# A pipeline over 32 images: one written order and bank table for each filling and each draining step, and another steady order

## The diff under test

`plan` and `run_steps` take the order and the table of each of the seven filling and seven draining steps from a tuple, so these 14 are written one by one, on TensorE, ScalarE, VectorE and GpSimd; the steady step keeps one order and table, both others than before. Uses of stages for which a step has no image are no longer in its tables. All arithmetic and the number of instructions of each kind stay. Two waits are added: `expert_bias` waits until the weights of the step before are drained, and `weights_copy` until the expert product of two images back has begun to be summed. The loads and stores of SyncE keep their order. Shown are parts of the tables and TensorE's orders of steps 0 to 2, of the steady steps and of the last three, and the beginning of VectorE's steady order.

```diff
@@ -52,179 +52,495 @@
     return c % 2, c // 2
 
 
-FILLING_USES = (
...
 STEADY_USES = (
-    ("A", ("scores", 0, 0), 0),
-    ("A", ("scores", 0, 1), 1),
-    ("B", ("scores_t", 0, 0), 3),
-    ("B", ("scores_t", 0, 1), 4),
-    ("A", ("keys", 0), 2),
-    ("A", ("keys", 1), 5),
-    ("P", ("attn", 0), 1),
...
+FILLING_USES = (
+    (
+        ("X", ("patches",), 3),
+        ("X", ("embed",), 2),
+    ),
+    (
+        ("X", ("patches",), 0),
+        ("E", ("norm1", 0), 2),
+        ("E", ("norm1", 1), 4),
+        ("X", ("embed",), 3),
+        ("E", ("query", 0), 4),
+        ("E", ("query", 1), 2),
+    ),
+    (
+        ("A", ("scores", 0, 0), 2),
...
 DRAINING_USES = (
-    ("T", ("router",), 0),
-    ("B", ("scores_t", 0, 0), 1),
-    ("B", ("scores_t", 0, 1), 2),
-    ("A", ("scores", 0, 0), 5),
...
-        for stage, name, bank in FILLING_USES if s < DEPTH else STEADY_USES if s < BATCH else DRAINING_USES:
+        for stage, name, bank in FILLING_USES[s] if s < DEPTH else STEADY_USES if s < BATCH else DRAINING_USES[s - BATCH]:
...
-        (filling if s < DEPTH else steady if s < BATCH else draining)(Step(s))
+        (filling[s] if s < DEPTH else steady if s < BATCH else draining[s - BATCH])(Step(s))
 
...
-            run_steps(body, body, body)
+            run_steps((body,) * DEPTH, body, (body,) * DEPTH)
...
@@ -788,6 +1168,7 @@
 
             def expert_bias(S):
                 if S.runs("F"):
+                    wait_read(pe, last_use(S, "weights"))
                     if S.has("F", 1):
                         pe.wait_ge(moe_copied, S.count("F", 1, back=1))
...
+            def fill_0(S):
+                patches_turned(S)
+                embed(S)
+
+            def fill_1(S):
+                prepare(S)
+                patches_turned(S)
+                norm1_turned(S, 0)
+                norm1_turned(S, 1)
+                embed(S)
+                query(S)
+
+            def fill_2(S):
+                scores(S, 0)
+                scores(S, 1)
+                scores(S, 2)
+                patches_turned(S)
+                scores(S, 3)
+                scores(S, 4)
+                scores(S, 5)
+                scores(S, 6)
+                embed(S)
+                norm1_turned(S, 0)
+                norm1_turned(S, 1)
+                shifted_query(S)
+                query(S)
+                keys_turned(S)
...
             def steady(S):
-                expert_out(S, "R", 4)
-                expert_out(S, "R", 5)
                 attend(S, "P", 5)
                 attend(S, "P", 6)
+                scores_t(S, 0)
                 scores(S, 0)
-                scores_t(S, 0)
                 keys_turned(S)
                 attn(S, 0)
                 attn(S, 1)
                 router(S)
-                scores_t(S, 1)
                 hidden2(S, 0)
                 scores(S, 1)
+                expert_out(S, "R", 4)
+                expert_out(S, "R", 5)
                 scores(S, 2)
+                scores_t(S, 1)
                 hidden2(S, 1)
                 logits(S)
                 expert_bias(S)
+                hidden1(S, "F", 1)
+                scores(S, 3)
+                scores(S, 4)
                 attend(S, "B", 0)
-                scores(S, 3)
-                hidden1(S, "F", 1)
-                scores(S, 4)
                 expert_out(S, "F", 0)
                 expert_out(S, "F", 1)
                 attend(S, "B", 1)
                 scores(S, 5)
                 scores_t(S, 2)
                 hidden2(S, 2)
+                scores_t(S, 3)
                 hidden1(S, "F", 2)
-                scores_t(S, 3)
                 patches_turned(S)
                 norm1_turned(S, 0)
                 hidden2(S, 3)
@@ -1015,72 +1521,232 @@
                 scores(S, 6)
                 attend(S, "B", 2)
                 attend(S, "B", 3)
+                expert_out(S, "F", 2)
+                expert_out(S, "F", 3)
                 scores_t(S, 5)
                 scores_t(S, 6)
                 shifted_query(S)
                 hidden2(S, 5)
+                norm1_turned(S, 1)
+                back(S)
+                weights_turned(S)
+                norm2_turned(S)
+                attend(S, "B", 4)
+                hidden1(S, "T", 0)
+                query(S)
...
+            def drain_4(S):
+                router(S)
+                logits(S)
+                hidden1(S, "F", 1)
+                expert_out(S, "R", 4)
+                expert_out(S, "R", 5)
+                hidden2(S, 0)
+                hidden2(S, 1)
+                back(S)
+                hidden1(S, "F", 2)
+                hidden2(S, 2)
                 hidden2(S, 3)
                 hidden2(S, 4)
-                norm1_turned(S, 0)
-                back(S)
-                norm1_turned(S, 1)
-                scores_t(S, 6)
-                hidden1(S, "T", 0)
+                expert_bias(S)
+                weights_turned(S)
+                hidden2(S, 5)
                 expert_out(S, "F", 0)
                 expert_out(S, "F", 1)
-                shifted_query(S)
-                norm2_turned(S)
-                weights_turned(S)
-                hidden2(S, 5)
                 expert_out(S, "F", 2)
                 expert_out(S, "F", 3)
-                attend(S, "B", 4)
-                query(S)
-
-            run_steps(filling, steady, draining)
+                hidden1(S, "T", 0)
+
+            def drain_5(S):
+                expert_out(S, "R", 4)
+                expert_out(S, "R", 5)
+                hidden1(S, "F", 1)
+                hidden1(S, "F", 2)
+                hidden2(S, 0)
+                hidden2(S, 1)
+                hidden2(S, 2)
+                hidden2(S, 3)
+                hidden2(S, 4)
+                hidden2(S, 5)
+                expert_bias(S)
+                back(S)
+                expert_out(S, "F", 0)
+                expert_out(S, "F", 1)
+                expert_out(S, "F", 2)
+                expert_out(S, "F", 3)
+
+            def drain_6(S):
+                expert_out(S, "R", 4)
+                expert_out(S, "R", 5)
+                back(S)
+
+            run_steps((fill_0, fill_1, fill_2, fill_3, fill_4, fill_5, fill_6), steady,
+                      (drain_0, drain_1, drain_2, drain_3, drain_4, drain_5, drain_6))
 
         @block.scalar
...
@@ -1170,6 +1836,7 @@
                     u = use(S, "weights")
                     if S.has("T", 2):
                         act.wait_ge(exact_stored, 32 * S.count("T", 1, back=2))
+                        act.wait_ge(chunks_done, S.count("T", CHUNKS, 1, back=2))
                     act.activation(exact_t[:, S.side("T"), :], take_from(u)[:, 0:HALF], ACT.Copy
                                    ).then_inc(exact_ready, 1)
...
+            def steady(S):
+                total1(S)
+                row_maximum(S, 0, 0)
+                row_maximum(S, 0, 1)
+                variance1(S)
+                attn_rows(S)
                 routed_low(S)
                 row_maximum(S, 1, 0)
                 row_maximum(S, 1, 1)
+                row_maximum(S, 2, 0)
+                row_maximum(S, 2, 1)
+                scale_chunk(S, 0)
+                scale_chunk(S, 1)
                 read_logits(S)
                 route(S, 1)
-                row_maximum(S, 2, 0)
-                scale_chunk(S, 0)
+                residual(S)
+                row_maximum(S, 3, 0)
+                row_maximum(S, 3, 1)
                 route(S, 2)
-                row_maximum(S, 2, 1)
```

More of the change, by code:

```diff
@@ L148 @@
[L148 to L151, removed]
+    ("A", ("scores", 4, 0), 4),
+    ("A", ("scores", 4, 1), 1),
+    ("A", ("scores", 5, 0), 0),
+    ("A", ("scores", 5, 1), 2),
+    ("B", ("scores_t", 2, 0), 5),
+    ("B", ("scores_t", 2, 1), 3),
+    ("F", ("hidden2", 2), 4),
+    ("B", ("scores_t", 3, 0), 0),
+    ("B", ("scores_t", 3, 1), 1),
+    ("F", ("hidden1", 4), 2),
+    ("F", ("hidden1", 5), 3),
+    ("X", ("patches",), 5),
@@ L162 @@
[L162 to L170, removed]
+    ("B", ("scores_t", 5, 0), 3),
+    ("B", ("scores_t", 5, 1), 1),
+    ("B", ("scores_t", 6, 0), 4),
+    ("B", ("scores_t", 6, 1), 2),
+    ("A", ("shifted", 0), 0),
+    ("A", ("shifted", 1), 5),
+    ("F", ("hidden2", 5), 3),
+    ("E", ("norm1", 1), 2),
@@ L220 @@
[L220 to L227, removed]
+    (
+        ("T", ("router",), 4),
+        ("A", ("scores", 0, 0), 0),
+        ("A", ("scores", 0, 1), 3),
+        ("B", ("scores_t", 0, 0), 1),
+        ("B", ("scores_t", 0, 1), 2),
+        ("A", ("scores", 1, 0), 5),
+        ("A", ("scores", 1, 1), 1),
+        ("F", ("hidden1", 2), 4),
+        ("F", ("hidden1", 3), 3),
+        ("B", ("scores_t", 1, 0), 2),
+        ("B", ("scores_t", 1, 1), 0),
+        ("T", ("logits",), 5),
+        ("F", ("hidden2", 0), 1),
+        ("P", ("attn", 0), 2),
+        ("P", ("attn", 1), 3),
+        ("B", ("scores_t", 2, 0), 5),
+        ("B", ("scores_t", 2, 1), 4),
+        ("A", ("scores", 2, 0), 0),
```

(259 more changed lines are left out.)

1457 lines of the change are left out of this document (1123 added, 334 removed).

## The computation

```python
h = _L0_tok_ref(x, L0_tok_W, L0_tok_b)            # patches @ W.T + b
h = jnp.concatenate([h, txt], axis=1)             # (32, 816, 64)
h = h + attn(_layernorm(h))                       # Q, K, V with biases; softmax(Q K^T / 8) V
h = h + ffn(_layernorm(h))
# ffn: expert_logits = softmax(relu(f @ router_w1 + b1) @ router_w2 + b2)
#      top_w, top_i = top_k(expert_logits, 2); routing_weights = softmax(top_w)
#      out = sum over the two chosen of six experts (64 -> 64 -> 64 -> 64, relu) of weight * expert(f)
```

## Where the time went without the edit

| | |
|---|---|
| time, median of 3 runs | 1051.51 us (1042.42 to 1054.82) |
| the profiled execution's own time | 1046.29 us |
| its span | 1044.4 us |
| TensorE (PE) busy | 981.3 us, 94% |
| VectorE (DVE) busy | 801.3 us, 77% |
| ScalarE (ACT) busy | 525.0 us, 50% |
| GpSimd (POOL) busy | 383.9 us, 37% |
| TensorE busy in 0 to 75 us | 35.0 us |
| TensorE busy in 75 to 130 us | 52.2 us |
| TensorE busy in 400 to 800 us | 397.3 us |
| TensorE busy in 980 to 1044 us | 50.5 us |
| TensorE's waits in 0 to 80 us, the longest | 12.2 us for a load of the patch bias, 8.6 us for the first normed tokens, 4.0 us for the prepared weights |
| TensorE's granted clock, 1000 to 1020 and 1020 to 1044 us | 0.83 and 0.88 (elsewhere 1.00) |
| the copy of the expert sums (once an image) | first at 168.0 us, last at 1039.5 us |

### Its profile

One profiled execution on the slowest core, in us unless ns is written; L12 is line 12 of the kernel. 1 busy time (PEld: TensorE's weight loads), 2 busy tenths in 40 slices (PEclk: granted clock), 3 DMA queues, 4 the chain that ended last, 5 costly groups with the idle time before them and its releaser, 6 DMA issues.

```text
span 1044.4 us, 21364 instructions
## 1 busy us (share of the span) xinstructions
PE 981.3 (94%) x6490; PEld 592.9 (57%) x6490; DVE 801.3 (77%) x2216; ACT 525.0 (50%) x1217; POOL 383.9 (37%) x452
## 2 busy tenths in 40 slices
PE   2379999999999999999999999999999999999976
PEld 1255556566656666566566556665665566555542
DVE  0466887888888888788888788888887778888663
ACT  0135555555554555555545555555555556555431
POOL 2234542444344343443443344434333343342110
PEclk9999999999999999999999999999999999999988
DMA  2110033332223333332223332322233322122333
GB/s 29 17 16 9 7 58 58 64 64 62 38 47 58 66 67 64 64 64 39 43 58 66 67 64 64 64 40 43 58 66 67 63 64 52 31 49 58 80 83 73
DMA packets 158602, 56.01 MB, mean 54 GB/s; under 512 B 119963, under 2 KB 158492, under 8 KB 158492
## 3 DMA queue, kind: packets, MB, share of 16 engines
q1 hardware_dynamic: 155784, 54.37, 26.7%
q10 hardware_dynamic: 2708, 0.28, 0.2%
HBM read 47.27 MB, written 7.31 MB: 52 GB/s over the span
## 4 chain that ended last, share of the span: by engine, by line
PE 73%; DVE 9%; DMA 9%; SPq 4%; issue 2%; ACT 1%; POOL 0%; DVEq 0%; ACTq 0%; POOLq 0%
PE ps_attn L771 13%; PE work L746 12%; PE work L786 12%; PE work L734 8%; DMA spread<-share_rows 7%; PE work L757 6%; PE ps_moe L799 6%; PE work L881 2%; PE work L838 2%; DVE row_max L1560 2%; DVE scaled L1583 2%; DMA share_rows<-exact_t 2%; PE work L899 2%; PE work L924 2%; PE work L859 2%
## 5 line engine op out<-in xcount | busy, mean ns | idle before, releaser
L1560 DVE TENSOR_REDUCE row_max<-work 128x1 f32<-128x408 f32 (+1 forms) x448 | 240.3, 572 | 80.7 <-PE work L757 80.3
L1121 ACT ACTIVATE probs<-work 128x408 f32<-128x408 f32 (+1 forms) x448 | 209.3, 510 | 90.9 <-PE work L746 87.3
L771 PE MATMUL ps_attn<-probs,keys 128*64 128x408 f32 x896 | 187.2, 519 | 0.0
L786 PE MATMUL work<-act,w 128*128 128x408 f32 x384 | 168.1, 538 | 0.1
L1134 ACT ACTIVATE act<-work 128x408 f32<-128x408 f32 x192 | 95.1, 514 | 145.2 <-PE work L734 133.4
L622 POOL TENSOR_TENSOR rstd<-var,minus_half 102x8 f32<-102x8 f32 x64 | 104.7, 1636 | 153.7 <-DVE var L1448 153.5
L1583 DVE SCALAR_TENSOR_TENSOR scaled<-work,minus_b,spread 128x408 f32<-128x408 f32 x192 | 121.5, 637 | 34.9 <-PE work L786 18.5
L652 POOL TENSOR_TENSOR max_diag<-ident,minus_max 128x512 fp32r<-128x512 f32 (+2 forms) x96 | 61.0, 637 | 193.6 <-DVE minus_max L1571 193.5
L610 POOL TENSOR_TENSOR mean<-total,one_of_d 102x8 f32<-102x8 f32 x64 | 13.0, 204 | 254.6 <-DVE total L1439 254.6
L757 PE MATMUL work<-x_hi,query_hi 64*128 64x408 f32 x448 | 95.1, 441 | 9.0 <-DVE row_max L1560 4.7
L771 PEld LDWEIGHTS ps_attn<-probs,keys 128*64 128x64 f32 x896 | 54.4, 136 | 79.2 <-issue 70.8
(11 more groups left out here) (161 smaller groups left out, 1738.9 us busy)
## 6 DMA issues: line engine op xcount, KB each, us to landing
spread<-share_rows SPq DMA_DIRECT2D x128, 306.0 KB, 5.6
pixels<-in_x SPq DMA_DIRECT2D x882, 7.0 KB
out<-result SPq DMA_DIRECT2D x32, 196.0 KB
share_rows<-exact_t SPq DMA_DIRECT2D x64, 9.6 KB
h<-in_txt SPq DMA_DIRECT2D x32, 8.0 KB
out<-result SPq DMA_DIRECT2D x32, 8.0 KB
pixels<-in_x ACTq DMA_DIRECT2D x14, 7.0 KB
w<-in_L_ffn_expert_w SPq DMA_DIRECT2D x4, 48.0 KB
```

The source lines that it names most:

```text
L771: mm = pe.matmul(ps_attn[h * D:(h + 1) * D, 0:HALF], keys[:, S.side(stage), t, :], probs[:, t, h * HALF:(h + 1) * HALF], start=(t == 0), s ...
L786: pe.matmul(bank[:, 0:HALF], w2[:, chunk(c)[1], :], act1[:, c % 4, :], start=True, stop=True).then_inc(filled, 1)
L1121: act.activation(probs[0:n, t, h * HALF:(h + 1) * HALF], take_from(u)[0:n, 0:HALF], ACT.Exp, scale=SCALE).then_inc(drained[u.bank], 1)
L1560: dve.tensor_reduce(row_max[0:n, t, h:h + 1], work[u.bank][0:n, 0:HALF], AX.X, ALU.max).then_inc(drained[u.bank], 1)
```

## On the chip

Change in run time: -3.1%.

The changed kernel takes 1014.86 us (1013.16 to 1018.41) against 1051.0 us, a ratio of 0.969 with a 95% interval of 0.965 to 0.973, so it is 3.1% faster. I had forecast 1038 us and no less than 1023. Its profiled execution has a span of 1013.3 us, 31.1 us less than before.

The account below looks back on a forecast made before the run. The prediction took TensorE to bound the kernel; 2 us from the steady order, 5 from the filling and 6 from the draining steps sum to 13 us, from 1051.5 to about 1038 us, 8 times in 10 between 1023 and 1053.

Parts of the forecast that it names:

- 5 + 2 + 6 = 13 us: Whole kernel: 5 us from the filling steps, 2 from the steady order, 6 from the end; 1051.5 to about 1038 us.
- The direction: Whole kernel: faster by over 1% given 0.60, within 1% 0.30, slower by over 1% 0.10.
- the bounding engine: Steady steps: TensorE bounds the kernel, with a step of 29.67 us that is matmuls end to end.
- the two new waits: The two added waits: they are for work done about a step before, and cost nothing.
- The steady order, forecast at 2 us: Steady steps: little is open to another order, so the new steady order was given 2 us.
- at most 0.2 us a step were open: Steady steps, TensorE busy 397.3 of 400 us: at most 0.2 us a step open, about 5 us in 25 steps.
- nine such blocks: Steady order: nine 64-row blocks before and after, so passages between products on 64 and 128 rows save nothing.
- The filling steps, forecast at 5 us: Start, up to 168 us: later images' blocks moved into TensorE's gaps and fewer bank waits may give 5 us.
- the slow first 75 us: Start: TensorE idles some 40 us, mostly first load, preparation and image 0's norm and scores, which no order shortens.
- The draining steps, forecast at 6 us: End, from 980 us: last image's weights turned ahead of the expert products and steps before packed closer, giving 6 us.

## Looking back

### Why the prediction was wrong: the filling steps give twice what I gave them and the steady ones four times, and the draining steps gain at another place

The main cause: the kernel became 3.1% faster (0.969, interval 0.965 to 0.973, from 1051 to 1015 us) because TensorE pauses less in all three phases and runs less of the filling steps at half speed, and each phase has its share by itself. With the new filling steps alone the kernel took 0.9895 of the time before (11 us less), with the new steady order alone 0.9919 (8.5 us less), with the new draining steps alone 0.9960 (4 us less). In the traces the spans fell by 12.1, 12.0 and 6.1 us, and by 31.1 us for the whole change. I had forecast 5 + 2 + 6 = 13 us.

**The direction and the bounding engine were right.** TensorE bounds the kernel, and the change makes it faster. Of the two new waits, said to cost nothing, TensorE's hardly shows: the product behind it waited 0.3 us once in the first 200 us of the trace after.

**The steady order, forecast at 2 us, gave 8.5 by the times and about 10 by the traces.** The prediction took a chain of matmuls end to end and 397 busy of 400 us as proof that at most 0.2 us a step were open. That step failed. After the change TensorE works on 2750 instead of 2706 products in the same 400 us with a slightly lower busy time, 395.9 us. Busy time counts a large product until its modelled end, 0.34 to 0.53 us, while the next of its kind may start after 0.34 us or sooner; pauses inside that difference are booked as work. A mean steady step was between 29.75 and 29.89 us in four executions with the old order and between 29.33 and 29.60 us in four with the new one, a mean difference of 0.40 us, 10 us over 25 steps.

**Counting the changes of product shape, I counted the wrong ones.** The prediction held that only a passage between products on 64 and on 128 rows costs time, found nine such blocks in either order, and concluded that nothing is saved. Start to start, the last product of a group takes 0.436 us ahead of another shape and 0.336 us ahead of its own (64-column products), 0.435 against 0.342 us (full ones), and 0.275 against 0.18 us (64-row ones). A passage between 64-column and full products costs the same 0.1 us as one to 64 rows. The rows of the trace before showed it: the attention group of 0.83 us followed a group of full 128x128 products (L786), and not a 64-row one.

```profile
515.46 0.69 PE work L786 x2
516.15 0.83 PE ps_attn L771 x4
516.98 0.69 PE ps_moe L799 x4
```

Behind a change the first products start apart as well: 0.39 against 0.34 us for 64-column ones, 0.29 against 0.185 for 64-row ones, and 0.447 against 0.342 for a full product of hidden 2. Of the passages between 64-column and full products the old step has three and the new one has one, 21 changes in all against 19. Compared place by place over 22 steps, with four traces of the old steady order and four of the new one, the products that stand beside a change in only one of the orders take 0.31 to 0.37 us a step less together. That is nearly all of the mean 0.40 us; it is read from traces, and no run shows it by itself. The Trainium skill, in "TensorEngine Tiling (Array Packing)", section Key Properties, says that "Changing tiling mode (not just tile) drains the TensorE"; the trace agrees in so far as each change here delays the next start by about 0.1 us.

**In the waits for banks the new steady order wins and loses about the same, and order and table cannot be moved apart.** In those eight traces the last product of hidden 2 ahead of the logits takes 0.45 to 0.54 us with the old order, where the logits' bank is still being read for row maxima, and 0.24 with the new one; but ahead of the scores of tile 4 there is a new wait of 0.32 to 0.48 us a step, as the new table gives them the bank of the logits before VectorE has read it. Taking two changes of shape out of the old order made the kernel 4.1% slower (1086 us), since the bank of the last hidden-layer product was wanted again at once and TensorE then waited 0.8 us in each step for VectorE to drain it. Putting two changes of shape back into the new order cost 20.6 us (1037.6 against 1017.0 us), where the products beside them account for 0.23 us a step, some 6 us; 0.43 us of the 0.72 us a step are waits that the trace lists. Which of the many bank choices, or of the new places in ScalarE's and VectorE's orders, does what was not isolated.

**The filling steps, forecast at 5 us, gave 11 to 12.** The prediction took the slow first 75 us as loads and dependences that no order shortens. It missed that TensorE ran at half speed, 1.2 GHz, for part of them: from 62.8 to 75.6 us the kernel before has 52 products in its profile and the changed one 104. One and the same kind of score product in that stretch, before and after (busy us, mean ns of one, idle us before):

```profile
L746 PE MATMUL work<-shifted_hi,x_lo 64*128 64x408 f32 x4 | 1.1, 538 | 0.0
```

```profile
L1126 PE MATMUL work<-shifted_hi,x_lo 64*128 64x408 f32 x12 | 2.1, 342 | 0.0
```

In these profiles the granted clock reads 1.00 all through this stretch, as its records begin only with the first change, at 76.3 us before and 62.7 us after; the durations show the half speed. In three more executions with the old filling order full speed came at 63 to 64 us and was lost again at 70 us. Summed up to step 7's patch copy, half speed holds for 74 to 77 us in these four and for 57 to 63 us in four with the new filling order (step 7 is the first steady one, and the patch copy one ScalarE instruction that every step with a new image has), and that copy comes at 180.6 to 182.7 us and at 168.0 to 168.8 us. From 46 to 62 us TensorE was busy for 9.6 us before and for 12.7 us after, as the embedding of the next image stands behind the first norm and not in front of it, and the first scores stand together. With that embedding moved back in front, full speed came at 72.6 us and step 7 5.6 us later, 3.8 us of it beside 9.9 us more at half speed. By that rate the 13.6 us less of half speed are some 5 us, an estimate, and some 7 us are left for shorter waits and pauses. That fits the waits listed for TensorE from its first normed tokens to that patch copy: 11.9 us before and 3.9 us after. How the gain divides between the two is not shown by a run. With TensorE warmed by idle products in its first long gap it reached full speed at 44 us, lost it again at 54, just where the score products stand, and the kernel took the same time (1.0015); an early warming that is lost again is worth nothing. The Trainium skill, in "TensorE: Matmul & The Clock Gate", Part 1, says that "the default state is throttled, and activity releases the throttle"; these runs agree, in the numbers just given.

**The draining steps, forecast at 6 us, gave 4 alone and 9 by the marks of the whole change, and not where I had put them.** From the weights of the last image to the end it takes 19.9 us before and 19.3 after, so its two transfers and last products hardly moved. The gain lies before them: one draining table for seven ever thinner steps let the first-layer products (L734) wait 5.9 us, 3.8 of it at once, for banks that VectorE drains only when the weights have landed, and behind that pause the granted clock was at half for 6.8 us. The profile after has neither, though a second profile of the changed kernel has 3.4 us at half speed from 989 us on. So the place of this term was wrong, and that its 6 us lie between the 4 and the 9 us is luck. Alone, the new draining steps took TensorE's listed waits in the last 85 us from 10.4 to 5.6 us, kept two stretches of 3.4 us at half speed, and gave 4 us. From step 31's patch copy to the end the old draining steps took 144.5 to 148.1 us in five executions, the new ones 142.0 us behind the old steady order and 137.4 to 140.5 us in three executions behind the new one; whether the rest comes from the clock's chance or from the state in which the steady order hands over stays open.

### What to carry to other kernels

A matrix engine that is 99% busy can still hold 1 to 2% of pauses: compare starts per stretch, or start to start within one group, and not busy time. Where an engine runs a written order against a table of buffers, order and table must be changed together: a move that should save 0.1 us at one place can uncover 0.8 us of a buffer's drain elsewhere. Filling and draining steps are worth an order and table of their own, since with stages missing the reuse of buffers that full steps cover lies bare.

### What the runs showed of the hardware

A change between products on 64 rows, on 64 columns and on the full array delays the next start by about 0.1 us whichever two of them meet, and the first products behind it start apart as well: 0.29 instead of 0.185 us for a 64-row pair, 0.39 instead of 0.34 for a 64-column pair, 0.447 instead of 0.342 for a full product of 408 columns. TensorE's full clock can be lost again soon after it was granted: after 32 idle products it was full from 44.2 us and at half from 54.4 to 78.3 us, with the engine busy for 63 to 88% of the time around it. In three executions with the new filling order it was granted at 50 to 51 us and lost again 3.4 us later, for 6.8 to 10.2 us. In one execution of the changed kernel it also fell twice for 3.4 us amid the steady steps, at 368 and 812 us, and the kernel ended 3.6 us later than in the other.
